# First pair's front end ahead of the weights' preparation, and its operands first in the load queue

## The diff under test

The loads are put in another order: the small columns, the identity and the input projection first, then the token weights and the patches of pair 0 in three parts each, the text, and then the other eleven constants. Engines start on the first three loads. The convolution is folded at once; then the steps named in EARLY are issued for pair 0, each engine its own, and only behind them what is left of the preparation. The pipeline leaves these steps out for pair 0 afterwards. The functions of the steps were moved up in the file and are the same but for the waits shown.

```diff
+EARLY = ("K mm0", "K mm1", "K mm2", "K pos", "F mean", "F sq", "F var", "F rstd", "F x0", "F in_u", "F u", "F in_z",
+         "F zs", "F xp", "F xd", "F dt", "F sp_v")
...
+        first = [(colt[:, :], cols), (ident_s[:, :], ident), (inw_s[:, :, :], inw)]
+        consts = [(xw_s[:, :, :], xw),
                   (dtw_s[:, :, :], dtw), (outw_s[:, :, :], outw), (qkw_s[:, :, :], qkw), (vw_s[:, :], vw),
                   (ow_s[:, :, :], ow), (w1_s[:, :, :], w1), (w2_s[:, :, :], w2), (wg_s[:, :], wg),
-                  (bg_s[:, :, :], bgrow), (ident_s[:, :], ident), (spread_s[:, :], spread)]
+                  (bg_s[:, :, :], bgrow), (spread_s[:, :], spread)]
+        ALL_FIRST = 16 * len(first)
...
+        def first_pair(steps):
+            for name in EARLY:
+                if name in steps:
+                    steps[name](0, 0)
+        def part(p):
+            return KT * p // 3, KT * (p + 1) // 3
...
-                    if name in steps and 0 <= i - lag < NP:
+                    if name in steps and 0 <= i - lag < NP and not (name in EARLY and i == lag):
                         steps[name](i - lag, (i - lag) % 2)
...
         @block.sync
+            for dst, src in first:
+                sp.dma_start(dst, src).then_inc(s["first_in"], 16)
+            for p in range(3):
+                k0, k1 = part(p)
+                sp.dma_start(tokw_s[:, k0:k1, :], tokw[:, k0:k1, :]).then_inc(s[f"tok_in{p}"], 16)
+                sp.dma_start(x_t[:, k0:k1, :], xh[0, :, k0:k1, :]).then_inc(s[f"tok_in{p}"], 16)
+            sp.dma_start(h_new[:, :, NIMG:T], txt[0]).then_inc(s["txt_in"], 16)
             for dst, src in consts:
                 sp.dma_start(dst, src).then_inc(s["consts_in"], 16)
-            sp.dma_start(x_t[:, :, :], xh[0]).then_inc(s["x_in"], 16)
-            sp.dma_start(h_new[:, :, NIMG:T], txt[0]).then_inc(s["txt_in"], 16)
...
         @block.scalar
-            act.wait_ge(s["consts_in"], ALL_CONSTS)
+            act.wait_ge(s["first_in"], ALL_FIRST)
...
             act.wait_ge(s["scaled_done"], 3)
-            act.wait_ge(s["prep_done"], 1)
-            act.wait_ge(s["folded"], 8)
...
+            first_pair(steps)
+            act.wait_ge(s["consts_in"], ALL_CONSTS)
+            act.wait_ge(s["prep_done"], 1)
+            act.wait_ge(s["folded"], 8)
+            program(steps)
...
         @block.tensor
-            pe.wait_ge(s["consts_in"], ALL_CONSTS)
+            pe.wait_ge(s["first_in"], ALL_FIRST)
             pe.wait_ge(s["preset_done"], PRESETS)
             pe.wait_ge(s["scaled_done"], 3)
-            pe.wait_ge(s["centered"], 3)
             pe.wait_ge(s["diag_done"], 1)
             for h in range(H2):
                 for k in range(TAPS):
                     last = mm(ap[:, 2 + h, k * 128:k * 128 + 128], mean_w[:, :], diag[:, h, k, :])
             last.then_inc(s["row_mm"], 1)
...
+            def tok(p):
+                k0, k1 = part(p)
+                def f(t, _):
+                    if t == 0:
+                        pe.wait_ge(s[f"tok_in{p}"], 32)
...
             def in_u(f, par):
                 pe.wait_ge(s["ln0_out"], f + 1)
+                if f == 0:
+                    pe.wait_ge(s["tap_done"], 1)
...
             def x_proj(f, par):
                 pe.wait_ge(s["zs_done"], f + 1)
                 need(pe, "ln3_lnv", f - 2)
+                if f == 0:
+                    pe.wait_ge(s["consts_in"], ALL_CONSTS)
...
+            first_pair(steps)
+            pe.wait_ge(s["consts_in"], ALL_CONSTS)
+            pe.wait_ge(s["centered"], 3)
             mm(ap[0:1, 1, 0:D], col("e1"), vw_s[:, :]).then_inc(s["vrow_mm"], 1)
...
         @block.vector
-            V.wait_ge(s["consts_in"], ALL_CONSTS)
+            V.wait_ge(s["first_in"], ALL_FIRST)
...
+            V.wait_ge(s["row_mm"], 1)
+            for h in range(H2):
+                last = V.tensor_tensor(tap_s[:, h, :, :], ap[:, 2 + h, :].rearrange("p (k n) -> p k n", k=TAPS),
+                                       inw_s[:, h:h + 1, :].to_broadcast([128, TAPS, 128]), ALU.mult)
+            last.then_inc(s["tap_done"], 1)
...
+            first_pair(steps)
+            V.wait_ge(s["consts_in"], ALL_CONSTS)
             blocks = [(outw_s, 0, H2), (ow_s, H2, GRP), (w2_s, H2 + GRP, FC)]
```

More of the change, by code:

```diff
@@ L223, in fusion_kernel @@
         s = {n: sem(n) for n in (
-            "consts_in", "preset_done", "a_exp", "a_done", "scaled_done", "row_sum", "row_mean", "centered",
+            "first_in", "tok_in0", "tok_in1", "tok_in2", "consts_in", "preset_done", "a_exp", "a_done", "scaled_done", "row_sum", "row_mean", "centered",
             "bias_mm", "vrow_mm", "vrow_done", "bv_done", "folded", "prep_done",
@@ L246, in upto @@
             return min(pairs, NP) if isinstance(pairs, int) else pairs
-        consts = [(colt[:, :], cols), (tokw_s[:, :, :], tokw), (inw_s[:, :, :], inw), (xw_s[:, :, :], xw),
+        first = [(colt[:, :], cols), (ident_s[:, :], ident), (inw_s[:, :, :], inw)]
+        consts = [(xw_s[:, :, :], xw),
                   (dtw_s[:, :, :], dtw), (outw_s[:, :, :], outw), (qkw_s[:, :, :], qkw), (vw_s[:, :], vw),
                   (ow_s[:, :, :], ow), (w1_s[:, :, :], w1), (w2_s[:, :, :], w2), (wg_s[:, :], wg),
-                  (bg_s[:, :, :], bgrow), (ident_s[:, :], ident), (spread_s[:, :], spread)]
+                  (bg_s[:, :, :], bgrow), (spread_s[:, :], spread)]
+        ALL_FIRST = 16 * len(first)
         ALL_CONSTS = 16 * len(consts)
@@ L270, in _ @@
         def _(sp):
+            for dst, src in first:
[5 more added lines that the diff above has]
+            sp.dma_start(h_new[:, :, NIMG:T], txt[0]).then_inc(s["txt_in"], 16)
             for dst, src in consts:
                 sp.dma_start(dst, src).then_inc(s["consts_in"], 16)
-            sp.dma_start(x_t[:, :, :], xh[0]).then_inc(s["x_in"], 16)
-            sp.dma_start(h_new[:, :, NIMG:T], txt[0]).then_inc(s["txt_in"], 16)
             def waits(*counts):
                 for name, count in counts:
-                    sp.wait_ge(s["consts_in"], 16)
+                    sp.wait_ge(s["first_in"], 16)
                     need(sp, name, count)
@@ L366, in select @@
                                    ).then_inc(s["wsel_in"], 16)
+            pool.wait_ge(s["first_in"], ALL_FIRST)
             pool.wait_ge(s["consts_in"], ALL_CONSTS)
@@ L579, in tables @@
                 return {name: loads(name, step) for name, step in steps.items()}
-            program(tables(
+            steps = tables(
                 {"F sq": square(0, sq0, fe[:, 0, 0:W], "ln0_mean"),
@@ L600, in _ @@
                 | {f"{A_OR_B[b]} o_ev{b}": o_evac(b) for b in range(PAIR)}
-                | {f"{A_OR_B[b]} rd{b}": inv_sum(b) for b in range(PAIR)}))
+                | {f"{A_OR_B[b]} rd{b}": inv_sum(b) for b in range(PAIR)})
+            first_pair(steps)
[3 more added lines that the diff above has]
+            program(steps)
         @block.tensor
@@ L617, in _ @@
             last.then_inc(s["row_mm"], 1)
[L619 to L642, removed]
+            def tok(p):
+                k0, k1 = part(p)
                 def f(t, _):
-                    if part == 0:
-                        pe.wait_ge(s["x_in"], 16 * t + 16)
+                    if t == 0:
+                        pe.wait_ge(s[f"tok_in{p}"], 32)
+                    if p == 0:
+                        need(pe, "x_in", 16 * t)
                         need(pe, "sp_step", 5 * (t - 1) + 2)
@@ L650, in f @@
                         last = mm(fe[:, 1, 0:PAIR * NPATCH], tokw_s[:, k, :], x_t[:, k, :], k == 0, k == KT - 1)
-                    if part == 2:
+                    if p == 2:
                         last.then_inc(s["tok_mm"], 1)
@@ L849, in expert @@
                 last.then_inc(s["y2_mm"], 1)
-            program(
+            steps = (
                 {"K mm0": tok(0), "K mm1": tok(1), "K mm2": tok(2),
@@ L868, in _ @@
                 | {f"{A_OR_B[b]} sel{b}": sums_to_rows(b) for b in range(PAIR)})
+            first_pair(steps)
+            pe.wait_ge(s["consts_in"], ALL_CONSTS)
+            pe.wait_ge(s["centered"], 3)
+            mm(ap[0:1, 1, 0:D], col("e1"), vw_s[:, :]).then_inc(s["vrow_mm"], 1)
+            for g in range(2 * GRP):
+                mm(ap[:, 0, 3 + g:4 + g], qkw_s[:, g, :], col("e1"))
+            for j in range(FC):
+                last = mm(ap[:, 0, 7 + j:8 + j], w1_s[:, j, :], col("e2"))
+            pe.wait_ge(s["vrow_done"], 1)
+            for g in range(GRP):
+                last = mm(ap[:, 1, g:g + 1], vrow[:, g, :, :].rearrange("p a b -> p (a b)"), unit_s[0:1, :])
+            last.then_inc(s["vrow_mm"], 1)
+            pe.wait_ge(s["bv_done"], 1)
+            for g in range(GRP):
+                mm(ap[:, 0, 0:1], ow_s[:, g, :], col("bv", g), g == 0, False)
+            mm(ap[:, 0, 0:1], center_w[:, :], col("e1"), False, False)
+            mm(ap[:, 0, 0:1], center_w[:, :], col("bo"), False, True)
```

(47 more changed lines are left out.)

## What the kernel has to compute

```python
h = concat([class_token, patches @ W + b], 1) * pos_embed   # 64 images, 65 tokens
h = concat([h, txt], 1)                                     # + 128 text tokens: T = 193
h = h + encoder(layernorm(h))
h = h + experts(layernorm(h))                               # one of 16 experts for each image

# encoder(x): a selective scan, attention and a two-layer network
u, z = split(x @ in_proj_w.T)
u  = silu(conv(u) + conv_b)
x_dbl = u @ x_proj_w.T
dt = softplus(x_dbl[..., :8] @ dt_proj_w.T + dt_proj_b)
for t: hs = exp(dt_t * A) * hs + (dt_t * u_t) * B_t ;  y_t = hs . C_t
m  = ((y + u * Dp) * silu(z)) @ out_proj_w.T
h1 = ln(m + x); h2 = ln(attention(h1) + h1); return ln(ffn(h2) + h2)
```

## The kernel as it stood

| | |
|---|---|
| median of 3 runs | 2517.42 us (2509.48 to 2519.73) |
| the profiled execution, its span | 2512.81 us, 2510.0 us |
| busy share of the span: TensorE, VectorE, ScalarE, GpSimd | 92%, 91%, 68%, 24% |
| busy us from 0 to 31.40 us: TensorE, VectorE, ScalarE | 9.34, 11.12, 1.70 |
| busy us from 31.40 to 62.84 us: TensorE, VectorE, ScalarE | 22.46, 2.03, 7.76 |
| busy us from 160 to 1000 us (840 us): TensorE, VectorE, ScalarE | 799.08, 806.65, 601.70 |
| granted TensorE clock in these three stretches | 0.93, 0.77, 0.99 |
| first scan starts at | 77.22 us |

### Its profile

One profiled execution on the slowest core, in us unless ns is written; L12 is line 12 of the kernel. 1 busy time (PEld: TensorE's weight loads), 2 busy tenths in 40 slices (PEclk: granted clock), 3 DMA queues, 4 the chain that ended last, 5 costly groups with the idle time before them and its releaser, 6 DMA issues. The chain is left out here.

```text
span 2510.0 us, 35145 instructions
## 1 busy us (share of the span) xinstructions
PE 2302.1 (92%) x13236; PEld 1355.6 (54%) x13236; DVE 2277.4 (91%) x1750; ACT 1714.3 (68%) x3110; POOL 590.0 (24%) x292
## 2 busy tenths in 40 slices
PE   5779999999999999999999999999999999999885
PEld 3445555555555555555555555555555555555442
DVE  2899999999999999999999999999999999999941
ACT  1556677777777777777767777777777777776643
POOL 0112123221313322131222122232312223221210
PEclk8799999999999999999999999999999999999997
DMA  2423333232333323233333323332332333232200
GB/s 78 161 101 115 107 110 135 102 133 99 106 128 110 134 103 133 94 109 130 110 110 127 117 103 110 122 123 103 134 113 107 110 118 127 102 134 89 109 12 11
DMA packets 69117, 275.02 MB, mean 110 GB/s; under 512 B 8539, under 2 KB 30948, under 8 KB 65252
## 3 DMA queue, kind: packets, MB, share of 16 engines
q1 hardware_dynamic: 66900, 268.55, 31.0%
q0 software_dynamic: 2048, 4.23, 0.6%
HBM read 258.52 MB, written 14.23 MB: 109 GB/s over the span
## 5 line engine op out<-in xcount | busy, mean ns | idle before, releaser
L1025 DVE TENSOR_TENSOR_SCAN hst<-dec,hst 128x1544 f32<-128x1544 f32 x256 | 882.1, 3456 | 1.2 <-POOL hst L343 1.2
L607 PE MATMUL yp<-hst,ident_s 128*128 128x386 f32 x2048 | 742.5, 506 | 9.2 <-DVE hst L1037 9.2
L343 POOL TENSOR_TENSOR hst<-dtu,bc_rep 128x772 f32<-128x772 f32 x128 | 338.6, 2655 | 915.4 <-PE yp L607 880.7
L469 ACT ACTIVATE dec<-dt,a_neg 128x384 f32<-128x384 f32 x1024 | 537.1, 603 | 19.9 <-DVE dt L993 10.0
L607 PEld LDWEIGHTS yp<-hst,ident_s 128*128 128x128 f32 x2048 | 382.6, 194 | 280.6 <-issue 35.4
L1037 DVE TENSOR_TENSOR hst<-hst,bc_rep 128x1544 f32<-128x1544 f32 x256 | 451.8, 1765 | 0.1
L1010 DVE TENSOR_TENSOR hst<-dtu,bc_rep 128x1544 f32<-128x1544 f32 x192 | 336.0, 1764 | 0.1
L496 ACT ACTIVATE pT<-ap 128x1544 f32<-128x1544 f32 (+1 forms) x128 | 186.2, 1455 | 192.7 <-PE ap L607 191.6
L1058 DVE TENSOR_REDUCE negm<-ap 128x8 f32<-128x1544 f32 (+1 forms) x128 | 225.2, 1760 | 32.4 <-issue 30.5
L607 PE MATMUL fe<-x,tap_s 128*128 128x386 f32 x512 | 180.5, 506 | 29.3 <-DVE x L876 29.3
L356 POOL TENSOR_TENSOR outb<-outb,hh 128x386 f32<-128x386 f32 x32 | 95.4, 2980 | 470.6 <-ACT outb L563 470.6
(11 more groups left out here) (167 smaller groups left out, 3029.2 us busy)
## 6 DMA issues: line engine op xcount, KB each, us to landing
bc_rep<-bc_scratch SPq DMA_DIRECT2D x256, 772.0 KB, 5.3
x_t<-in_xh SPq DMA_DIRECT2D x32, 1176.0 KB, 8.5
h_scratch<-h_new SPq DMA_DIRECT2D x32, 193.0 KB, 2.5
h_res<-h_scratch SPq DMA_DIRECT2D x32, 193.0 KB, 6.1
out<-outb SPq DMA_DIRECT2D x32, 193.0 KB, 2.7
wsel<-in_wexp POOLq DMA_DIRECT2D x64, 64.5 KB, 2.1
h_new<-in_txt SPq DMA_DIRECT2D x32, 128.0 KB, 3.1
bc_scratch<-xd SPq DMA_DIRECT2D x32, 48.2 KB, 1.6
```

Of the source, the lines that this page charges most:

```text
L343: pool.tensor_tensor(hst[:, c % SLOTS, j0:j0 + HALF, :], dtu[:, par, half:half + 1, :].to_broadcast([128, HALF, W]), bc_rep[:, g % 2, 0, j ...
L469: last = A(dec[:, slot, j, :, 1:T], src, ACT.Exp, scale=a_neg[:, k:k + 1])
L607: return pe.matmul(out_ps, lhsT, rhs, start=first, stop=last)
L1025: V.tensor_tensor_scan(x, dec[:, slot, :, :, :].rearrange("p j b t -> p (j b t)"), x, 0.0, ALU.mult, ALU.add).then_inc(s["scan_done"], 1)
```

## Measured

Run time went down by 0.84%.

The changed kernel takes 2492.99 us (median of 6 runs, 2484.96 to 2496.69) beside 2512.34 us for the kernel before (6 runs, 2506.29 to 2519.73): a ratio of 0.9916, with a 95% interval of 0.9891 to 0.9941. The profiled execution after took 2484.96 us, the fastest of its six; its span is 2483.1 us.

The account below looks back on a forecast made before the run. It took a serial start-up chain to bound the kernel: constants land, weights are prepared, pair 0 runs alone. 13.8 us before the softplus plus 1.6 of waiting made about 15; 16 below 2517.42 gave 2501 us, between 2493 and 2509.

Parts of the forecast that it names:

- a lead at the start is carried whole: From about 80 us VectorE hardly pauses, so a start that comes earlier should reach the end whole.
- The way to a slower kernel: Shifted start worsens the rhythm of loads and buffers: 0.6 us a pair over 32 pairs, about 2521 us; slower 0.03.
- the tokens start earlier: Token matmuls of pair 0 on TensorE start at about 11.5 us instead of 31.42, 20 us earlier.
- rest of the preparation: Small matmuls and folds, 7.7 us, now stand between dt projection and softplus; folds end near 49.0 us against 62.84.
- wait for the tokens of the second pair: VectorE's 1.6 us of waiting for pair 1's tokens should go, since their patches are requested earlier.
- The level: The forecast counted from a median of 2517.42 us, which looked a little high against the profiled 2512.81.
- the three parts would hardly hold up the tokens: Token operands, 2.35 MB more, pass by about 12 us, so their parts hardly delay token matmuls starting at about 11.5.

## Looking back

### Why the direction and the mechanism were right, and the time fell just under the range

**Main cause.** The kernel became 19.4 us faster (2492.99 against 2512.34 us) because its first scan starts 19.1 us earlier (58.11 against 77.22 us), and this lead reaches the end. Order of issue and order of loads do it together: with the new order of issue and the old loads the first scan led by 6.3 us and the kernel was 6.7 us faster; with the new loads and the old order of issue it was 3.8 us later and the kernel 2.5 us slower.

**That a lead at the start is carried whole: right.** Five kernels with leads from -3.8 to 19.1 us changed the median by +2.5 to -19.4 us, each within 2 us of its lead. The way to a slower kernel that the forecast saw, a worse rhythm of loads and buffers among the later pairs, found no support; its price of 0.6 us a pair came from no row.

**The parts of the sum.** The forecast took a lead of 15.4 us from three terms: the tokens start earlier, the rest of the preparation (small matmuls, many of them one column wide, and the folding of gains and biases into weights) then stands in the way of the softplus, and VectorE no longer waits for the tokens of the second pair. These held to 0.7 us. It put two others at nothing: the tokens and the first input projection became shorter.

| term, us of lead | forecast | measured |
|---|---|---|
| tokens start earlier (31.42 to 11.13) | 20.0 | 20.3 |
| token matmuls shorter (7.74 to 5.09) | 0 | 2.65 |
| first input projection shorter (8.26 to 6.91) | 0 | 1.35 |
| rest of the preparation ahead of the softplus | -6.2 | -6.9 |
| wait for the tokens of the second pair | 1.6 | 1.7 |
| first scan | 15.4 | 19.1 |

**The steps that failed.** The forecast of 2501 us was 8.0 us above the measured 2492.99, and 0.01 us would have put that inside its range of 2493 to 2509. Two steps make up the 8.0 us: 5.1 are the level that it counted from, 2.9 the gain (19.4 us instead of 16.4). Without either one the result would have lain in the range.

*The level.* The forecast took 16 us off 2517.42, the median of three runs. It noted that this looked high, and allowed for it only by taking 16 instead of 15.4. Over six runs the kernel before has 2512.34, over 31 others 2510.66. The range of 8 us to either side was narrow for a kernel whose six runs spread over 13 us. By the times alone the gain is not clearly other than forecast: 16 us is a ratio of 0.9936, inside the measured interval (0.9891 to 0.9941). It is the traces that show 19.1 us of lead instead of 15.4.

*The duration of the tokens.* The forecast moved each stage with the duration that it had had in the old place, 7.74 us for the tokens. That duration held a clock, which its trace shows (0.64 from 30 to 40 us) and which was taken as given. In the kernel before, the granted clock fell to 0.50 at 27 us, among the one-column matmuls of the preparation, and the tokens began at that level and ran at 0.62 in the mean. Now they follow the full-width matmuls of the fold (the folding of the convolution into the input projection) without a pause and take 5.09 us. By the rate of its records the fold runs at the lower level itself, and the clock comes up among the first tokens, at about 12 us. Wherever tokens followed the fold directly they took 4.85 or 5.09 us. With 24 one-column matmuls put in between they took 6.58 us, and with a wait of 3.14 us in their place 7.18.

*The duration of the projection: open.* Its 1.35 us came with the clock as well, which returned 3.0 us behind its start (at 25.3 us) instead of 5.7 (at 50.9), but nothing here shows why. In the six kernels the first projection took 6.91, 7.15, 7.98, 8.18, 8.26 and 8.38 us, each time behind the same matmuls and the same idle 3.05 us, and the new order of issue with the old loads had the longest. The small matmuls of the preparation are as loose: 8.52 us in the changed kernel, 10.13 to 10.18 in three others with the same order of issue. That the changed kernel had the shortest of both among the four kernels with the new order is luck as far as the runs show, and one trace of each kernel is all there is.

**The loads.** That the three parts would hardly hold up the tokens was right: there was no idle time in front of them. VectorE began at 4.70 us, where 5 was forecast, and 2.9 us lay between its start and TensorE's, where 2.6 were. With a wait for all three parts at the first token matmul, the first scan came 8.5 us later: 3.3 are the wait, 2.1 the slower tokens, and 3.1 slower stages behind them, which may not be due to the wait.

### What to carry to other kernels

At the start of a pipelined kernel, reorder the loads and the issue together: here either alone gave 6.3 us and -3.8 us, and both gave 19.1. A stage that is moved need not keep its duration: look at what TensorE will do just before it in the new place, and price it by a row at that clock (here 5.09 or 7.74 us for the same 42 matmul records). Where rows of the same stage differ for no reason that the trace shows, as the projection's 6.91 to 8.38 us, give the term a range. Count from a base of more than three runs when the change is under one per cent.

### What the runs showed of the hardware

- The clock can fall while TensorE is busy. With 24 one-column matmuls ahead of the tokens, in 7.0 us of them without idle time, the granted clock went from 1.00 to 0.50, the lower of its two levels (1.2 GHz against 2.4), and came back among the full-width token matmuls that followed:

```profile
14.00:15.00 1.00, 1.00 (x11) 1.00 1.06 347
15.00:16.00 1.00, 1.00 (x7) 0.55 1.11 365
...
20.00:21.00 1.00, 1.00 (x7) 0.50 0.07 16
21.00:22.00 1.00, 1.00 (x7) 0.53 0.00 0
22.00:23.00 1.00, 1.00 (x12) 1.00 0.00 0
```

- The column of granted clocks does not show the level ahead of its first recorded change. The first 16 records of every kernel here, the fold, show 1.00 and yet run at some 6 or 7 a microsecond, like the tokens at 0.50 in the rows above; in the changed kernel the rate rises to 11 at about 12 us with the column still at 1.00. In the kernel that waited for 3.14 us behind the fold, the tokens began at 6 or 7 a microsecond, under 1.00, and rose to 10 and 11 at 19 us. There the rate of the records, not the column, tells the clock:

```profile
10.00:11.00 1.00, 1.00 (x7) 1.00 1.02 276
11.00:12.00 1.00, 1.00 (x8) 1.00 1.07 287
12.00:13.00 1.00, 1.00 (x11) 1.00 1.04 218
```

The Trainium skill, page "TensorE: Matmul & The Clock Gate", section "Part 1: The HAM clock gate (the "warmup" mystery)", says that "the default state is throttled, and activity releases the throttle". The slow fold at the start (429 ns a record in the mean, against 282 in the tokens behind it) agrees with that.
